# Audio tower, delta-rule solve: plain products and additions in place of updates with a scalar

## The edit

Three things change in the solve. First, on VectorE the update of row s by row r, one operation with a scalar for each s, becomes a product of row r with the keys, for all rows of the block below r at once, and an addition. The keys for this are multiplied beforehand by beta, fade (the exponential of the decay) and the inverse norms; the solved rows stay in psum, only multiplied by the mask, and beta and the norm are applied to the sums at the end. Both heads are taken by one operation in weighing, summing, spreading and copying. Second, one table of decays per block replaces the table of single steps and the table of sums. Third, GpSimd's solve does the fade before the addition, right behind the product with the mask and with no wait between them. The diff, with most removed lines of the solve left out:

```diff
@@ -65,13 +65,12 @@
 
 
 MASK_AT = places_of(lambda a, n: n)
-STEP_AT = places_of(lambda a, n: n - 1)
-PAST_AT = places_of(lambda a, n: n if a else 0)
+FADE_AT = places_of(lambda a, n: 2 * n - 1 if a else n - 1)
 
 
 def steps_to(c, upper=False):
 
-    return 178 * c + (27 * UPPER + 7 if upper else 0)
+    return 337 * c + (51 * UPPER - 2 if upper else 0)
 
 
...
@@ -918,11 +915,15 @@
         def _(pool):
             steps = [0]
 
-            def link(ins):
+            def done(ins):
 
                 steps[0] += 1
                 ins.then_inc(pool_step, 1)
-                pool.wait_ge(pool_step, steps[0])
+                return steps[0]
+
+            def link(ins):
+
+                pool.wait_ge(pool_step, done(ins))
 
             tt = nc.gpsimd.tensor_tensor
 
@@ -953,23 +954,22 @@
             def logs(c, part):
 
                 if c:
-                    for hh in range(2):
-                        pool.wait_ge(head_step[hh], steps_to(c - 1, True) if part else steps_to(c))
-                for b, (a, n) in enumerate(BLOCKS):
-                    if (b < UPPER) == bool(part):
-                        w = 2 * (ROWS - a)
-                        if a:
-                            tt(ar(PA0 + PAST_AT[b], (PAST_AT[-1], 2), (w, n), (1, w)), ar(M0 + MASK_AT[b], (0, 2), (w, n), (1, w)),
-                               grid(gg, H * TP, 2 * c * TP + a, (TP, 2), (1, n), (0, w)), ALU.mult)
-                        last = tt(ar(ST0 + STEP_AT[b], (STEP_AT[-1], 2), (w, n - 1), (1, w)), ar(M0 + MASK_AT[b] + w, (0, 2), (w, n - 1), (1, w)),
-                                  grid(gg, H * TP, 2 * c * TP + a + 1, (TP, 2), (1, n - 1), (0, w)), ALU.mult)
+                    pool.wait_ge(solve_step, steps_to(c - 1, True) if part else steps_to(c))
+                mine = [(b, a, n, 2 * (ROWS - a)) for b, (a, n) in enumerate(BLOCKS) if (b < UPPER) == bool(part)]
+
+                def row(b, k, m=1):
+                    w = 2 * (ROWS - BLOCKS[b][0])
+                    return ar(FA0 + FADE_AT[b] + k * w, (FADE_AT[-1], 2), *([(w, m)] if m > 1 else []), (1, w))
+
+                for b, a, n, w in mine:
+                    m = n if a else n - 1
+                    last = tt(row(b, 0, m), ar(M0 + MASK_AT[b] + (n - 1) * w, (0, 2), (-w, m), (1, w)),
+                              grid(gg, H * TP, 2 * c * TP + a + n - 1, (TP, 2), (-1, m), (0, w)), ALU.mult)
                 link(last)
                 for k in range(1, 4):
-                    for b, (a, n) in enumerate(BLOCKS):
-                        if a and (b < UPPER) == bool(part):
-                            w = 2 * (ROWS - a)
-                            x = [ar(PA0 + PAST_AT[b] + i * w, (PAST_AT[-1], 2), (1, w)) for i in (k - 1, k)]
-                            last = tt(x[1], x[1], x[0], ALU.add)
+                    for b, a, n, w in mine:
+                        if a:
+                            last = tt(row(b, n - 1 + k), row(b, n - 2 + k), row(b, n - 1 - k), ALU.add)
                     if k < 3:
                         link(last)
                 last.then_inc(sums_made, 1)
@@ -981,17 +981,11 @@
 
             def keys(c):
 
-                pool.wait_ge(coef_done, 3 * c + 1)
+                pool.wait_ge(coef_done, 3 * c + 2)
                 for r, n in ((1, 15), (16, 15)):
                     m = r - 1 + (15 if r > 1 else 15)
                     tt(ar(KK0[c % 2] + 32 * r, (992, 2), (32, n), (1, m)), ar(KQS0 + 64 * r + 1, (2048, 2), (64, n), (1, m)),
                        grid(minus, 2 * T, r, (T, 2), (1, n), (0, m)), ALU.mult).then_inc(kk_made, 1)
-                pool.wait_ge(kk_made, 3 * c + 2)
-                pool.wait_ge(fade_made, 1)
-                for r, n, d in ((1, 3, 3), (4, 25, 4)):
-                    last = tt(ar(KI0[c % 2] + 4 * r, (4 * T, 2), (4, n), (1, d)), ar(KK0[c % 2] + 33 * r - 1, (992, 2), (33, n), (-1, d)),
-                              grid(fade, H * TP, 2 * c * TP + r, (TP, 2), (1, n), (0, d)), ALU.mult)
-                last.then_inc(kk_made, 1)
 
             def rows(c):
 
@@ -1003,24 +997,24 @@
                     last = nc.gpsimd.tensor_copy(ar(G30 + LATE * hh, (2 * LATE, T), (2, T - ROWS), (1, 2)),
                                                  ar(KQS0 + 2048 * hh + 33 + ROWS, (64, T), (1, T - ROWS), (0, 2)))
                 last.then_inc(rows3_made, 1)
-                pool.wait_ge(coef_done, 3 * c + 2)
-                link(tt(ar(W30, (2 * LATE, T), (LATE, 2), (1, LATE)), ar(M30, (LATE, T), (0, 2), (1, LATE)),
-                        grid(bk, 4 * T, 2 * T * (c % 2), (1, T), (T, 2), (0, LATE)), ALU.mult))
 
             def solve(c):
 
                 pool.wait_ge(decays3_made, c + 1)
-                pool.wait_ge(kk_made, 3 * c + 3)
+                pool.wait_ge(kk_made, 2 * c + 2)
+                pool.wait_ge(rows3_made, c + 1)
                 for r in range(T - 1, -1, -1):
-                    v = ar(G30 + 2 * LATE * r, (1, 2 * LATE))
-                    link(tt(v, v, ar(W30 + 2 * LATE * r, (1, 2 * LATE)), ALU.mult))
+                    v = ar(G30 + 2 * LATE * r, (LATE, 2), (1, LATE))
+                    valued = done(tt(v, v, ar(M30 + LATE * r, (0, 2), (1, LATE)), ALU.mult))
                     if r == 0:
+                        pool.wait_ge(pool_step, valued)
                         break
                     below = ar(G30, (2 * LATE, r), (1, 2 * LATE))
+                    done(tt(below, below, ar(D30[c % 2] + 2 * LATE * r, (0, r), (1, 2 * LATE)), ALU.mult))
+                    pool.wait_ge(pool_step, valued)
                     link(tt(ar(P30, (2 * LATE, r), (LATE, 2), (1, LATE)), ar(G30 + 2 * LATE * r, (0, r), (LATE, 2), (1, LATE)),
                             ar(KK0[c % 2] + 32 * r, (1, r), (992, 2), (0, LATE)), ALU.mult))
                     link(tt(below, below, ar(P30, (2 * LATE, r), (1, 2 * LATE)), ALU.add))
-                    link(tt(below, below, ar(D30[c % 2] + 2 * LATE * r, (0, r), (1, 2 * LATE)), ALU.mult))
                     if c and r == 28:
                         logs(c, 0)
                     if c and r == (20, 14, 20)[c - 1]:
@@ -1041,8 +1035,9 @@
                 pool.wait_ge(ct_done, 2 * c)
                 link(tt(ar(P30, (2 * LATE, T), (LATE, 2), (1, LATE)), ar(G30, (2 * LATE, T), (LATE, 2), (1, LATE)),
                         grid(weigh, 8 * T, 4 * T * (c % 2) + 2 * ROWS, (0, T), (2 * T, 2), (1, LATE)), ALU.mult))
-                tt(xx(ROWS, (1024, 2), (32, T), (1, T - ROWS)), ar(P30, (LATE, 2), (2 * LATE, T), (2, T - ROWS)),
-                   ar(P30 + 1, (LATE, 2), (2 * LATE, T), (2, T - ROWS)), ALU.add).then_inc(x3_done, 1)
+                x = xx(ROWS, (1024, 2), (32, T), (1, T - ROWS))
+                link(tt(x, ar(P30, (LATE, 2), (2 * LATE, T), (2, T - ROWS)), ar(P30 + 1, (LATE, 2), (2 * LATE, T), (2, T - ROWS)), ALU.add))
...
@@ -1056,6 +1051,9 @@
             pool.wait_ge(mask_made, 1)
             logs(0, 1)
             logs3(0)
+            pool.wait_ge(fade_made, 1)
+            pool.wait_ge(beta_done, 1)
+            tt(fade[:], fade[:], beta[:], ALU.mult).then_inc(fade_beta, 1)
             keys(0)
             rows(0)
...
@@ -1334,11 +1332,16 @@
 
                 dve.wait_ge(inv_done, 2 * c + 1)
                 if c:
-                    dve.wait_ge(kk_made, 3 * c)
-                ts(minus[:], inv[:, 0], -1.0, None, ALU.mult).then_inc(coef_done, 1)
-                if c == 0:
+                    dve.wait_ge(kk_made, 2 * c)
+                else:
+                    dve.wait_ge(fade_beta, 1)
                     dve.wait_ge(beta_done, 1)
-                tt(bk[:, c % 2], beta[:, 2 * c:2 * c + 2, 0:T], inv[:, 0], ALU.mult).then_inc(coef_done, 1)
+                two = slice(2 * c, 2 * c + 2)
+                scaled = tt(minus[:], fade[:, two, 0:T], inv[:, 0], ALU.mult)
+                scaled.then_inc(minus_half, 1)
+                tt(bk[:, c % 2], beta[:, two, 0:T], inv[:, 0], ALU.mult).then_inc(coef_done, 1)
+                dve.wait_ge(minus_half, c + 1)
+                stt(minus[:], minus[:], -1.0, inv[:, 0], ALU.mult, ALU.mult).then_inc(coef_done, 1)
                 dve.wait_ge(inv_done, 2 * c + 2)
                 tt(weigh[:, c % 2].rearrange("p h (t i) -> p h t i", i=2), grid(share, 2 * TP, 0, (0, 2), (2, T), (1, 2)),
...
                 last.then_inc(mask_made, 1)
 
+            def done(ins):
+
+                ins.then_inc(solve_step, 1)
+                steps_of[0] += 1
+                return steps_of[0]
+
+            def after(count):
+
+                dve.wait_ge(solve_step, count)
+
             def solve(c):
 
...
+                def sums(b):
                     a, n = BLOCKS[b]
                     w = 2 * (ROWS - a)
...
+                    return done(nc.vector.tensor_reduce(ps(2 * S + 288, (w // 2, 2 * n), (1, w // 2)),
+                                                        ar(TT0, (w, 2 * n), (2, w // 2), (1, 2)), AX.X, ALU.add))
+
+                def scales(b):
                     a, n = BLOCKS[b]
```

(142 more changed lines are left out.)

52 lines of the change are left out of this document (6 added, 46 removed).

## The program it belongs to

```python
q = l2norm(silu(h @ Wq)); k = l2norm(silu(h @ Wk)); v = silu(h @ Wv)   # 8 heads of 64
beta = sigmoid(h @ Wb); g = -exp(A_log) * softplus(h @ Wa + dt_bias)
beta_e = beta * m; g_e = where(m, g, 0)             # m: the token is routed to expert e
def step(S, x):
    qt, kt, vt, bt, gt = x
    S = S * exp(gt)
    kv = einsum('bhk,ebhkv->ebhv', kt, S)
    delta = (vt - kv) * bt
    S = S + kt * delta
    return S, einsum('bhk,ebhkv->ebhv', qt * scale, S)
core = einsum('ble,eblhv->blhv', w_full, o)         # mixes the experts of each token
core = core * rsqrt(mean(core * core) + 1e-5) * o_norm_weight * gate
out = core @ Wo
```

## Where the time went without the edit

| | before |
|---|---|
| time, median of 3 | 606.87 us (605.43 to 607.81) |
| profiled execution | 604.7 us, span 603.2 us |
| VectorE (DVE) busy | 496.5 us, 82% |
| TensorE (PE) busy | 414.5 us, 69% |
| GpSimd (POOL) busy | 379.5 us, 63% |
| ScalarE (ACT) busy | 283.9 us, 47% |
| window 265 to 360 us (solve of c = 1) | DVE 90.78, POOL 84.97, PE 63.90, ACT 41.16 us busy of 95.00 |

### Profiler output for the unedited kernel

How to read it: one execution, slowest core, us unless ns; L and a number is a source line. 1 busy time by engine, 2 the same in 40 slices (tenths; PEclk the granted TensorE clock), 3 DMA queues, 4 the chain that set the end, 5 groups by cost and what they waited for, 6 DMA issues and landing times. The chain is left out here.

```text
span 603.2 us, 14797 instructions
## 1 busy us (share of the span) xinstructions
PE 414.5 (69%) x5688; PEld 298.8 (50%) x5688; DVE 496.5 (82%) x1853; ACT 283.9 (47%) x511; POOL 379.5 (63%) x712
## 2 busy tenths in 40 slices
PE   4897395598939889415068998644489625398657
PEld 3775274475716666113026974532466323375527
DVE  4987749437589999979999969899997799999153
ACT  5234533587566656505145648351725442315170
POOL 1663003310469888889898989889898989881000
PEclk9999567598769878857568999677879766889588
DMA  8500000000002481152001000720000000000003
GB/s 194 150 1 1 2 0 1 0 1 3 3 0 73 112 171 39 35 96 47 1 2 37 36 2 2 165 50 1 2 1 1 2 2 2 1 1 1 4 0 136
DMA packets 35414, 20.72 MB, mean 34 GB/s; under 512 B 25616, under 2 KB 31120, under 8 KB 35216
## 3 DMA queue, kind: packets, MB, share of 16 engines
q1 hardware_dynamic: 35344, 19.78, 13.6%
HBM read 11.45 MB, written 8.32 MB: 33 GB/s over the span
## 5 line engine op out<-in xcount | busy, mean ns | idle before, releaser
L1472 DVE TENSOR_TENSOR psum<-psum,arena 128x192 f32<-128x192 f32 (+2 forms) x192 | 81.2, 469 | 0.0
L523 PE MATMUL psum<-hnT,keep 128*128 128x512 f32 x128 | 68.4, 684 | 18.3 <-ACT kqs L755 15.9
L1476 DVE TENSOR_TENSOR arena<-arena,psum 128x192 f32<-128x192 f32 (+2 forms) x192 | 79.5, 454 | 0.0
L1023 POOL TENSOR_TENSOR arena<-arena 128x360 f32<-128x360 f32 (+14 forms) x120 | 70.8, 590 | 9.4
L1022 POOL TENSOR_TENSOR arena<-arena 128x360 f32<-128x360 f32 (+14 forms) x120 | 69.8, 582 | 9.4
L1020 POOL TENSOR_TENSOR arena<-arena 128x360 f32<-128x360 f32 (+14 forms) x120 | 66.7, 556 | 9.4
L620 PEld LDWEIGHTS psum<-keep,gbuf 128*128 128x128 f32 x248 | 58.4, 310 | 16.5 <-issue 7.8
L582 PE MATMUL psum<-sq,keep 128*128 128x512 f32 x48 | 34.5, 885 | 42.4 <-DVE gbuf L1498 42.4
L1436 DVE SCALAR_TENSOR_TENSOR psum<-arena,psum 128x8 f32<-128x8 f32 (+6 forms) x336 | 60.5, 246 | 0.0
L620 PE MATMUL psum<-keep,gbuf 128*128 128x128 f32 x248 | 56.2, 379 | 5.1 <-DVE gbuf L1527 5.1
L523 PEld LDWEIGHTS psum<-hnT,keep 128*128 128x128 f32 x128 | 26.6, 217 | 53.4 <-ACT kqs L755 24.7
(11 more groups left out here) (230 smaller groups left out, 1047.1 us busy)
## 6 DMA issues: line engine op xcount, KB each, us to landing
scratch<-s SPq DMA_DIRECT2D x24, 256.0 KB, 2.8
arena<-scratch SPq DMA_DIRECT2D x24, 256.0 KB, 5.3
arena<-in_xT_dram SPq DMA_DIRECT2D x3, 672.0 KB
out_dram<-h SPq DMA_DIRECT2D x7, 256.0 KB, 2.0
keep<-in_late_dram SPq DMA_DIRECT2D x1, 1453.5 KB, 6.8
arena<-in_early_dram SPq DMA_DIRECT2D x1, 896.0 KB, 4.9
arena<-in_xT_dram SPq DMA_DIRECT2D x1, 588.0 KB
out_dram<-h SPq DMA_DIRECT2D x1, 192.0 KB, 1.9
```

The source lines that it names most:

```text
L523: mm(psum[:, o, :], wproj[1 - w][:, c * 128:(c + 1) * 128], hnT[:, b:b + 4].rearrange("p b j t -> p (b j t)"), start=True, stop=True).then ...
L1023: link(tt(below, below, ar(D30[c % 2] + 2 * LATE * r, (0, r), (1, 2 * LATE)), ALU.mult))
L1472: done(hh, tt(ps(S * hh, (w, a), (1, w)), ps(2 * S + 192 * hh + k * w, (0, a), (1, w)), key(hh, a + k, (1, a), (0, w)), ALU.mult))
L1476: done(hh, tt(col(hh, 0, a), col(hh, 0, a), ps(S * hh, (w, a), (1, w)), ALU.add))
```

## Expected

VectorE and GpSimd, solving side by side, were taken to bound the kernel, GpSimd later. Gains of 24 us (c = 0 to 2) and 6.5 us (c = 3), less 3 us, gave 606.9 - 27.5 = 579 us, range 568 to 592.

## Measured

Change in run time: -5.5%.

| | before | after |
|---|---|---|
| time, median | 606.15 us (604.97 to 607.81, 4 runs) | 573.08 us (572.19 to 573.69, 4 runs) |
| ratio, 95% interval | | 0.945 (0.942 to 0.948) |
| VectorE busy | 496.5 us | 464.8 us |
| GpSimd busy | 379.5 us | 352.1 us |
| TensorE busy | 414.5 us | 411.3 us |

A forecast was written before the change was run, and what follows sets the result against it.

The forecast's parts named there:

- GpSimd is the later engine, and its gain sets c = 0 to 2: Head pairs c = 0 to 2: GpSimd ends after VectorE, so its 8 us a solve set the gain, 24 us.
- GpSimd loses 8 us a pair: GpSimd's solve: 4.8 us from waits removed, 3 us from the one-step table's products, small edits nearly cancelling; about 8 us.
- the wait: GpSimd's rows: a waited-for link costs about 0.08 us; two of four links a row go, 4.8 us a solve.
- The decay table: GpSimd's solve: the separate one-step table loses seven products, estimated at 0.45 us on average, 3 us.
- VectorE loses 6 to 7 us a solve: VectorE's solve of seven blocks: about 0.9 us saved a block, from updates, values and merged heads; 6 to 7 us.
- values with a plain mask: VectorE's blocks: values save 0.07 us a pair.
- the forecast that wide blocks gain nothing: VectorE's updates: product and sum save some 0.6 us in narrow blocks, almost nothing at width 56.
- I take off 3 us for the longer coefficient chain at the start and for TensorE and ScalarE work that begins to show: Start of the kernel and work beside the solves: 3 us of the gain is lost again.
- the forecast by pair: Four head pairs: 8 us gained in each of c = 0 to 2, 6.5 us in c = 3, where VectorE ends last.
- The way to a slower end: VectorE's operations wait for the operation two before, so it ends last and GpSimd's gain is slack: about 611 us, chance 0.03.

## Looking back

### Why the prediction came out near, and which of its steps missed

Forecast were 579 us, in a range from 568 to 592; measured were 573.1 us. The main cause of the measured outcome is that the two engines that solve side by side and meet at the end of every head pair were both shortened: GpSimd by 12 us (in the second pair), VectorE by 6 to 9 us of work and, in the first two pairs, by the 4.0 and 5.2 us that it had waited for GpSimd. Neither half would have done: with GpSimd's work put back nearly as it was, the new VectorE code gave 602.2 us beside 608.0; with only GpSimd's two waits a row taken out of the old kernel it took 596.7 us beside 606.7. The two gains, 5.8 and 10.0 us, make 16 us; together the change gave 33 us. (Without the parts ahead of and behind the four pairs the gains are 9.1 and 10.2 us, and 34.0 us together.) A pair is counted here from the start of one pair's transposes on VectorE to the next. The waits of VectorE's transposes for GpSimd in the kernel before (us, times, longest); the kernel after has none:

```profile
DVE arena L1507 <- POOL s L1044: 11.6, 3, 5.2
```

"GpSimd is the later engine, and its gain sets c = 0 to 2": the first half was right. VectorE's transposes waited 4.0, 5.2 and 2.5 us for it before, and with only its waits put back into the new kernel the time rose to 588.7 us and they waited 6.3 and 6.9 us. The second half held in no pair exactly: after the change GpSimd ends 0.7 and 0.6 us ahead of VectorE in the first two, whose gain of 11.0 and 12.0 us stops where VectorE takes over, and in the third ScalarE decides.

"GpSimd loses 8 us a pair": too small, it is 12 us (97.7 to 85.7 us for c = 1, where it never stood idle for another engine). The mis-sized term is the wait, taken as 0.08 us, the visible gap. Counted from the start of one operation to the start of the next, the product with the mask fell from 9.1 to 5.4 us over a pair's 31 rows, and the fade together with its place in the row by another 3.7 us: 7.4 us instead of 4.8. An operation that waits gives up not only the gap but the overlap with the end of the one before: a long one started 0.08 us after that end with a wait and 0.03 us before it without. The decay table gave 2.8 us (forecast 3), the small table of faded keys 0.7 us; the rest is 1.0 us for another product that went, less 0.6 us for one that came, and smaller pieces.

"VectorE loses 6 to 7 us a solve": without its idle time it lost 8.8, 7.7, 6.4 and 9.1 us in the four pairs. By line, from start to start, in c = 3 (92.1 to 83.1 us): values with a plain mask 9.0 to 5.8 us, forecast at 2 us (0.07 us a pair of values, where the starts in narrow blocks show 0.29 before and 0.16 us now), measured 3.2; updates 13.3 to 11.5 us, in line with the forecast that wide blocks gain nothing; joined copies and spreading 1.5 us; weighing, sums and the new scaling together cost 0.7 us more. The term that was missing is the product of the block's rows with its decays, 5.1 to 1.8 us (in the other pairs from 5.4, 3.9 and 3.7 us to 1.8, which is much of why the pairs gained unevenly). Its groups before and after (busy us, mean ns, idle before):

```profile
L1460 DVE TENSOR_TENSOR psum<-arena 128x32 f32<-128x32 f32 (+5 forms) x48 | 20.1, 462 | 0.0
```

```profile
L1455 DVE TENSOR_TENSOR psum<-psum,arena 128x24 f32<-128x24 f32 (+5 forms) x48 | 9.5, 243 | 0.0
```

A quarter of its elements went, but above all it read rows and decays both from sbuf before and reads the rows from psum now: with the rows back in sbuf the smaller product took 4.9 us in c = 0. Putting the rows back in sbuf, together with scalar updates, took 596.9 us; scalar updates with the rows in psum took 578.4 us. The second kernel's updates read the row unsolved, so it computes other numbers with the same shapes. So about 18 us (17 by the ratios to the kernel before) hang on where the rows stand and 5 us on the form of the update that the change is named after. In the kernel before fewer operations read twice from sbuf than in that run, so its 18 us are not a part of the 33.

"I take off 3 us for the longer coefficient chain at the start and for TensorE and ScalarE work that begins to show": this step failed. The longer chain cost nothing (the first copy of the solve came at 174.0 us, before at 174.4, both with a granted clock of 1.00 in the first 60 us), but VectorE stood idle 12.3 us in c = 2 (6.2 us for ScalarE's copies of the scores, 6.1 us for its squares), where it had waited 2.5 us for ScalarE before, and c = 2 took 98.2 us where it had taken 97.2. The copies came 17 us earlier than before and VectorE was ready for them 25 us earlier. This also undid the forecast by pair: the gains were 11.0, 12.0, -0.9 and 12.0 us instead of 8, 8, 8 and 6.5, with 2.3 us lost behind the last pair, where TensorE was still at the gates until 525.6 us when the transposes ended at 523.7 us. Larger gains in three pairs and a larger loss in one nearly cancelled: that the sum landed only 6 us off is in part luck.

The way to a slower end, that alternating products and sums would stall on the operation two before, did not happen: a pair of dependent operations on 8 to 16 elements started 0.16 to 0.22 us after the last pair, where pairs of scalar updates start 0.27 to 0.28 us apart.

What made the rows' place so dear is seen in the kernel with scalar updates and the rows in sbuf. Two products of 192 elements with both operands in sbuf took 2.11 us beside a busy GpSimd and 0.62 us beside an idle one. Of 96 products that read the solved rows and their other operand from sbuf 37 took over 0.6 us, and each of these ended 0.05 to 0.43 us after the end of a GpSimd operation; of 144 that spread solved rows with one operand in psum none took over 0.6 us. The Trainium skill, page "SBUF — State Buffer", section "SBUF: two separate sides", says that a VectorE operation with two sbuf inputs and a GpSimd operation that reads sbuf take a shared pair of ports as an exclusive lock: the one that starts first has it for its whole instruction, and the other waits. The traces agree, by where those 37 products ended.

### What to carry to other kernels

When two engines share a loop and meet at its end, count both before and after: the gain is that of the later one down to where the other takes over, and a change that shortens both can be worth more than the sum of its halves, here 33 against 16 us. Then ask what the third engine, with slack so far, will do once both come 25 us earlier. On VectorE beside a busy GpSimd, try to keep one operand of a product in psum; in this kernel that was worth more (18 us) than the form of the update (5 us).

### What was not expected of the hardware

- A VectorE product of 192 elements with both operands in sbuf took 0.35 us each time beside an idle GpSimd (four of them) and 0.44 to 1.87 us beside a busy one (twelve), in the kernel with scalar updates and the rows in sbuf. There 24 elements took 504 ns on average and 144 took 326: the number of elements did not decide.
- On GpSimd a wait for the operation before costs 0.10 to 0.12 us: 0.29 us from start to start of a 0.21 us operation with it, 0.17 us without.
- Removing time ahead of a pair can move idle time between pairs: with GpSimd's waits put back, c = 2 became 5 us shorter and c = 3 6 us longer. Which job of ScalarE catches VectorE next was seen, not varied; no run changed ScalarE's order, so how much of the 12.3 us could be won there is open.
- Up to the first copy of the solve the same code took 173.8 us in one profiled execution and 178.1 us in another, with a granted TensorE clock of 1.00 and 0.91 in the first 60 us. Why the clock differed is not shown.
